# Broadcasting reciprocals with pairs of 64-row matmuls in two PSUM banks, one of them shared with the layer 0 transposes

### What does this kernel compute?

```python
def _cin(inputs, params):          # inputs (512, 40, 32)
    res = inputs
    outs = []
    for wq, wk, wv, cw in params:  # cw: (1, 40 * fields, 200)
        x0_wk = inputs * wk
        x0_wv = inputs * wv
        xi_wq = res * wq
        phi = jnp.einsum('bfk,bgk->bkfg', x0_wk, xi_wq)
        alpha = jax.nn.softmax(phi, axis=2)
        x = alpha * jnp.transpose(x0_wv, (0, 2, 1))[:, :, :, None]
        x = x.reshape(Bb, Kk, -1)
        out = jnp.einsum('bkc,cj->bjk', x, cw[0])
        outs.append(out)
        res = out
    cat = jnp.concatenate(outs, axis=1)
    return cat.sum(axis=-1)
```

### What was edited?

`psB` becomes two banks and `psM` one. `spread` takes, for each of the three parts, two matmuls of 64 rows each: one reads partitions 0 to 63 and writes bank 0 of `psB`, the other reads partitions 64 to 127 and writes bank 1. The sums are written to other partitions so that this holds (`sum_tile`, `bcast_k`), and `normalise` reads both banks. Groups 1 and 2 of layer 0's transposes use bank 1 of `psB`, groups 0 and 3 use `psM`; all four now stand around `ksum(t - 2, 1)`, right behind chunk 3, and the first `spread` of a tile waits for the copy of group 2. Chunks 8 and 9 follow each other in both halves, and ScalarE's `out_copy` comes behind chunk 9. The last stage transposes through banks 1 and 2 of `psA` and sums in bank 0 of `psA` or in `psM`. In the start-up, two orders on ScalarE and GpSimd move.

```diff
...
 NCH0 = -(-C0 // CH0)
-ROUNDS = ((0, 4, 0), (4, 8, 1), (12, 13, 0), (8, 12, 1))
+ROUNDS = ((0, 4, 0), (4, 8, 1), (12, 13, 1), (8, 12, 0))
 PRODUCT0 = (0, 1, 2, 3, 4, 5, 6, 7, 12, 8, 9, 10, 11)
...
+def exp_first(t):
+    return starts(t) and t != -2
+
+
 def pos(n):
     return not isinstance(n, int) or n > 0
+
+
+def sum_tile(ul):
+    return 2 * (ul % 2) + ul // 2
...
         psS = pb("psS", [P, 512])
-        psB = pb("psB", [P, 512])
+        psB = pb("psB", [P, 2, 512])
         psZ = pb("psZ", [P, 512])
-        psM = pb("psM", [P, 2, 512])
+        psM = pb("psM", [P, 512])
+        turn = (psM, psB[:, 1])
...
                     for ul in range(GU):
-                        mm = nc.tensor.matmul(psS[32 * ul:32 * ul + 32, 0:G], ones_f[:, h], E[:, e, fa, ul * G:(ul + 1) * G],
+                        mm = nc.tensor.matmul(psS[32 * sum_tile(ul):32 * sum_tile(ul) + 32, 0:G], ones_f[:, h], E[:, e, fa, ul * G:(ul + 1) * G],
                                               start=h == 0 and fa == 0, stop=h == 1 and fa == FA - 1, skip_group_check=True)
...
                     pe.wait_ge(norm_done, 2 * i + p)
+                if h == 0 and p == 0 and live(t + 4):
+                    pe.wait_ge(misc_used, MISC * (t + 4) + 3)
                 for n in range(3):
...
                     for j in range(2):
-                        mm = nc.tensor.matmul(psB[:, j * G:(j + 1) * G], bck[:, h, 2 * p + j, :], r_part[:, n, :],
-                                              start=n == 0 and j == 0, stop=n == 2, skip_group_check=True)
+                        rows = slice(64 * j, 64 * j + 64)
+                        mm = nc.tensor.matmul(psB[:, j, 0:G], bck[rows, h, 2 * p + j, :], r_part[rows, n, :],
+                                              start=n == 0, stop=n == 2)
                 mm.then_inc(spread_done, 1)
...
                         pe.wait_ge(q_steps, Q_STEPS * (T - 1) + 1)
-                if pos(MISC * T + (0, 0, 1, 2)[j]):
-                    pe.wait_ge(misc_used, MISC * T + (0, 0, 1, 2)[j])
+                if j == 1 and pos(T - 4):
+                    pe.wait_ge(norm_done, 4 * (T - 4))
+                if pos(MISC * T + (0, 0, 2, 1)[j]):
+                    pe.wait_ge(misc_used, MISC * T + (0, 0, 2, 1)[j])
                 lo, hi, bank = ROUNDS[j]
...
                     n = min(CH0, C0 - c * CH0)
-                    mm = nc.tensor.transpose(psM[0:n, bank, (c - lo) * P:(c - lo + 1) * P], arg0[:, s_of[0], c * CH0:c * CH0 + n], ident[:])
+                    mm = nc.tensor.transpose(turn[bank][0:n, (c - lo) * P:(c - lo + 1) * P], arg0[:, s_of[0], c * CH0:c * CH0 + n], ident[:])
                 mm.then_inc(misc_done, 1)
...
             def l0_product(T, c0, c1):
-                pe.wait_ge(misc_used, MISC * T + (4 if c1 > 9 else 3))
+                pe.wait_ge(misc_used, MISC * T + 4)
                 for i in range(c0, c1):
...
                     n = min(CH0, C0 - c * CH0)
-                    mm = nc.tensor.matmul(psM[:, 0, 0:J], y0T[0:n, c, :], cw0_sb[0:n, c, :], start=i == 0, stop=i == NCH0 - 1)
+                    mm = nc.tensor.matmul(psM[:, 0:J], y0T[0:n, c, :], cw0_sb[0:n, c, :], start=i == 0, stop=i == NCH0 - 1)
                 if c1 == NCH0:
...
                 for c in range(4 * r, 4 * r + 4):
-                    mm = nc.tensor.matmul(psA[:, n % 3, 0:J], y0T[0:CH1, (c % 8), :], big[0:CH1, c, :], start=c == 0, stop=c == NCH1 - 1)
+                    mm = nc.tensor.matmul((psA[:, 0] if n % 2 == 0 else psM)[:, 0:J], y0T[0:CH1, (c % 8), :], big[0:CH1, c, :], start=c == 0, stop=c == NCH1 - 1)
                 mm.then_inc(f_mm, 1)
...
                 for c in range(4 * r, 4 * r + 4):
-                    mm = nc.tensor.transpose(psM[0:CH1, r % 2, (c % 4) * P:(c % 4 + 1) * P], zb[:, n % 2, c * CH1:(c + 1) * CH1], ident[:])
+                    mm = nc.tensor.transpose(psA[0:CH1, 1 + r % 2, (c % 4) * P:(c % 4 + 1) * P], zb[:, n % 2, c * CH1:(c + 1) * CH1], ident[:])
                 mm.then_inc(f_tr, 1)
-                if r == 0 and n > 2:
-                    pe.wait_ge(f_out, n - 2)
+                if r == 0 and n > 1:
+                    pe.wait_ge(f_out, n - 1)
                 if r:
...
                             first_rounds(2)
-                        chunks(8)
+                        chunks(8, 9)
                         if live(T):
                             l0_product(T, 11, NCH0)
-                        chunks(9)
...
                             sums(t - 1, 1, (e + 3) % 4)
+                        chunks(3)
+                        if live(T):
+                            l0_transpose(T, 0)
+                            l0_transpose(T, 1)
                         if live(t - 2):
                             ksum(t - 2, 1, s, (e + 1) % 4)
-                        chunks(3, 4, 5)
-                        if live(T):
-                            l0_transpose(T, 0)
-                            l0_transpose(T, 1)
+                        if live(T):
+                            l0_transpose(T, 2)
+                            l0_transpose(T, 3)
+                        chunks(4, 5)
                         if live(t - 1):
...
                         if live(T):
-                            l0_transpose(T, 2)
+                            l0_product(T, 0, 2)
                         chunks(7)
                         if live(T):
-                            l0_transpose(T, 3)
-                        if live(T):
-                            l0_product(T, 0, 2)
-                        chunks(8)
-                        if live(T):
                             l0_product(T, 2, 4)
+                        chunks(8, 9)
                         if live(t - 1):
...
                             first_rounds(1)
-                        chunks(9)
                         if live(T):
...
                 n = min(CH0, C0 - lo * CH0)
-                nc.scalar.copy(y0T[0:n, lo:hi, :].rearrange("p c n -> p (c n)"), psM[0:n, bank, 0:(hi - lo) * P]).then_inc(misc_used, 1)
+                nc.scalar.copy(y0T[0:n, lo:hi, :].rearrange("p c n -> p (c n)"), turn[bank][0:n, 0:(hi - lo) * P]).then_inc(misc_used, 1)
...
                     act.wait_ge(ks_done, T)
-                nc.scalar.copy(o0[:], psM[:, 0, 0:J]).then_inc(misc_used, 1)
+                nc.scalar.copy(o0[:], psM[:, 0:J]).then_inc(misc_used, 1)
...
-                    if h == (0 if starts(t) else 1) and live(t + 4):
+                    if h == (0 if exp_first(t) else 1) and live(t + 4):
                         exp0(t + 4, s)
...
                             q_cast(t + 2, s, 0)
-                        chunks(3, 4)
-                        if live(T):
-                            chunk_copy(T, 0)
-                            chunk_copy(T, 1)
-                        chunks(5)
-                        if live(T):
-                            chunk_copy(T, 2)
-                        chunks(6, 7)
-                        if live(T):
-                            chunk_copy(T, 3)
+                        chunks(3)
+                        if live(T):
+                            for j in range(4):
+                                chunk_copy(T, j)
+                        chunks(4, 5, 6, 7)
                         if s == 1 and live(t + 3):
...
                             a_casts(t + 3, 2)
-                        chunks(3, 4, 5, 6, 7, 8)
+                        chunks(3, 4, 5, 6, 7, 8, 9)
                         if live(T):
                             out_copy(T)
-                        chunks(9)
...
                 nc.scalar.copy(y0T[0:CH1, 4 * (m % 2):4 * (m % 2) + 4, :].rearrange("p c n -> p (c n)"),
-                               psM[0:CH1, m % 2, :]).then_inc(f_cp, 1)
+                               psA[0:CH1, 1 + m % 2, :]).then_inc(f_cp, 1)
...
                     build_v(t, s)
+                if starts(t) and live(t + 5):
+                    args0(t + 5, 1 - s)
                 if live(t + 2):
...
                     q_diff(t + 2, s, 1)
-                if starts(t) and live(t + 5):
-                    args0(t + 5, 1 - s)
                 if live(t + 4) and not starts(t):
...
                 dve.wait_ge(misc_used, MISC * T + 5)
-                v.tensor_tensor(qf[:, 0, :], psM[:, 0, 0:J], w(4, G), ALU.mult).then_inc(q_steps, 1)
+                v.tensor_tensor(qf[:, 0, :], psM[:, 0:J], w(4, G), ALU.mult).then_inc(q_steps, 1)
...
                 x = E[:, e, :, p * 2 * G:(p + 1) * 2 * G]
-                v.tensor_tensor(x, x, psB[:, 0:2 * G].unsqueeze(1).to_broadcast((P, FA, 2 * G)), ALU.mult).then_inc(norm_done, 1)
+                x = x.rearrange("p f (j g) -> p f j g", j=2)
+                v.tensor_tensor(x, x, psB[:, :, 0:G].unsqueeze(1).to_broadcast((P, FA, 2, G)), ALU.mult).then_inc(norm_done, 1)
...
                 dve.wait_ge(f_mm, (n + 1) * NCH1 // 4)
-                v.tensor_copy(zS[:, n // 2, (n % 2) * J:(n % 2 + 1) * J], psA[:, n % 3, 0:J]).then_inc(f_out, 1)
```

(13 more changed lines are left out.)

### Where does the old version spend its time?

One profiled execution on the slowest core, in us unless ns is written; L12 is line 12 of the kernel. 1 busy time (PEld: TensorE's weight loads), 2 busy tenths in 40 slices (PEclk: granted clock), 3 DMA queues, 4 the chain that ended last, 5 costly groups with the idle time before them and its releaser, 6 DMA issues.

```text
span 2700.0 us, 106198 instructions
## 1 busy us (share of the span) xinstructions
PE 2604.8 (96%) x35456; PEld 2185.0 (81%) x35456; DVE 2069.4 (77%) x2577; ACT 1741.3 (64%) x4097; POOL 2086.8 (77%) x1729
## 2 busy tenths in 40 slices
PE   4999999999999999999999999999999999999899
PEld 3788888888888888888888888888888888888689
DVE  6778788788878788887878888887878888887620
ACT  2767666666667666666667666666666666666522
POOL 7788888888888888888888888888888888888100
PEclk8999999999999999999999999999999999999999
DMA  4322222222222222222222222222222222223295
GB/s 138 112 54 58 57 55 58 51 63 49 58 56 56 57 57 58 49 64 51 57 56 57 57 55 58 51 63 50 58 57 56 57 56 59 49 64 90 47 231 111
DMA packets 420895, 178.20 MB, mean 66 GB/s; under 512 B 343152, under 2 KB 419952, under 8 KB 420080
## 3 DMA queue, kind: packets, MB, share of 16 engines
q1 hardware_dynamic: 420848, 177.55, 28.5%
HBM read 96.59 MB, written 80.77 MB: 66 GB/s over the span
## 4 chain that ended last, share of the span: by engine, by line
PE 92%; ACT 3%; DVE 2%; issue 2%; POOL 1%; ACTq 0%; DMA 0%; SPq 0%; POOLq 0%; DVEq 0%
PE psM L426 22%; PE psS L372 17%; PE psA L356 16%; PE psZ L399 13%; PE psB L384 10%; PE psM L418 7%; PE psA L452 3%; PE psZ L404 3%; ACT E L586 2%; PE psS L437 1%; PE psM L467 1%; DVE E L856 1%; POOL arg L703 0%; DVE psS L841 0%; ACT o L603 0%
## 5 line engine op out<-in xcount | busy, mean ns | idle before, releaser
L586 ACT ACTIVATE E<-psA 128x400 f32<-128x400 f32 x2560 | 1170.3, 514 | 788.2 <-PE psA L356 788.0
L856 DVE TENSOR_TENSOR E<-E,psB 128x2000 f32<-128x2000 f32 x512 | 1140.1, 2227 | 263.3 <-PE psB L384 262.9
L356 PE MATMUL psA<-q_st,a_diag 128*128 128x200 bf16 x5120 | 704.7, 252 | 42.3 <-ACT E L586 42.2
L426 PE MATMUL psM<-cw_sb,y0T 124*128 124x200 f32 (+1 forms) x3328 | 743.3, 344 | 0.0
L356 PEld LDWEIGHTS psA<-q_st,a_diag 128*128 128x128 bf16 x5120 | 497.6, 119 | 158.6 <-ACT E L586 73.1
L426 PEld LDWEIGHTS psM<-cw_sb,y0T 124*128 124x128 f32 (+1 forms) x3328 | 534.2, 191 | 15.5
L372 PE MATMUL psS<-E,ones_f 128*32 128x200 f32 x10240 | 485.4, 334 | 0.8 <-ACT E L586 0.8
L737 POOL TENSOR_TENSOR arg<-arg,s 128x1600 f32<-128x1600 f32 x124 | 451.5, 3641 | 9.7
L735 POOL TENSOR_TENSOR arg<-arg,rec 128x1600 f32<-128x1600 f32 x124 | 357.1, 2880 | 98.9 <-DVE rec L814 98.9
L399 PE MATMUL psZ<-E,v_st 128*32 128x200 f32 x8192 | 393.4, 332 | 0.0
L372 PEld LDWEIGHTS psS<-E,ones_f 128*32 128x32 f32 x10240 | 307.4, 109 | 103.1 <-ACT E L586 1.3
(11 more groups left out here) (49 smaller groups left out, 2131.2 us busy)
## 6 DMA issues: line engine op xcount, KB each, us to landing
q_st<-q_parts SPq DMA_DIRECT2D x256, 200.0 KB, 3.6
a_diag<-a_parts SPq DMA_DIRECT2D x2048, 3.8 KB
q_parts<-q_out SPq DMA_DIRECT2D x128, 250.0 KB, 2.0
E<-z_dram SPq DMA_DIRECT2D x64, 250.0 KB, 9.4
q_parts<-q_out SPq DMA_DIRECT2D x128, 100.0 KB, 2.0
z_dram<-zS SPq DMA_DIRECT2D x512, 25.0 KB, 1.5
out<-ks SPq DMA_DIRECT2D x512, 0.8 KB
z_dram<-zS SPq DMA_DIRECT2D x512, 12.5 KB, 1.4
```

Of the source, the lines that this page charges most:

```text
L356: mm = nc.tensor.matmul(psA[:, bank, j * G:(j + 1) * G], a_diag[:, s, u, :, fa], q_st[:, s, u, :], start=True, stop=True)
L426: mm = nc.tensor.matmul(psM[:, 0, 0:J], y0T[0:n, c, :], cw0_sb[0:n, c, :], start=i == 0, stop=i == NCH0 - 1)
L586: nc.scalar.activation(E[:, e, c // 2, (c % 2) * 2 * G:(c % 2 + 1) * 2 * G], psA[:, ARG_BANK[c], 0:2 * G], ACT.Exp).then_inc(exp_done, 1)
L856: v.tensor_tensor(x, x, psB[:, 0:2 * G].unsqueeze(1).to_broadcast((P, FA, 2 * G)), ALU.mult).then_inc(norm_done, 1)
```

### How long did it take before?

| | before |
|---|---|
| median of 3 runs | 2702.81 us (2702.53 to 2705.7) |
| profiled execution, its own time | 2701.74 us |
| its span in the profile | 2700.0 us |
| TensorE matmul (PE) busy | 2604.8 us, 96% |
| weight loads (PEld) busy | 2185.0 us, 81% |
| VectorE (DVE) busy | 2069.4 us, 77% |
| ScalarE (ACT) busy | 1741.3 us, 64% |
| GpSimd (POOL) busy | 2086.8 us, 77% |
| PE's share of the chain that ended last | 92% |
| of it `spread` (psB L384) | 10% |
| `spread` matmuls | 3072, in 512 calls |
| PE idle ahead of `arg_chunk`, released by ACT's exponentials | 42.2 us in 136 waits |

### Did it help?

About level: a run takes 0.38% more time than it did.

The changed kernel takes 2713.3 us (median of 6 runs, 2711.42 to 2715.96) against 2702.67 us of the kernel before, measured beside it: a ratio of 1.0038, 95% interval 1.0025 to 1.0051. It is slower by 0.4%, where 2655 us had been forecast. The span of its profiled execution is 2712.1 us.

A forecast was written before the change was run, and what follows sets the result against it. The prediction took TensorE to bound the steady state, with 128 periods of 19.62 us. A net saving of 0.37 us a period, 47 us in all, gave 2655 us, with a range of 2603 to 2730 us.

The forecast's parts named there:

- The two 64-row matmuls of a pair overlap: In the spreads on TensorE: pairs running side by side cut a spread from 0.51 to 0.26 us, saving 1.0 us a tile.
- Each change of the array's shape: On TensorE: about 0.1 us each, seven new around the spreads and two around the k sums, giving back 0.9 us.
- TensorE's net gain: On TensorE, per period: savings less added costs leave about 0.3 to 0.4 us.
- The loop through GpSimd: From GpSimd's last weighting to the first transposes, 0.39 us slack: holds the period near 19.2 us even with cheap shape changes.
- The new ends of halves: At ScalarE's exponentials: two come earlier, easing the waits by perhaps 0.2 us a period.
- The way to the slower side: On TensorE: pairs do not overlap or shape changes cost 0.2 us; period grows some 0.5 us, 2767 us; slower 0.25.

### Why was the prediction wrong?

The forecast was 2655 us, a gain of 47 us; the changed kernel took 2713.3 us, 10.6 us more than before. A period below is the time from one tile to the next, of which there are 128.

The main cause of the measured 0.4% loss is a loop between the engines that the new order of TensorE's program closed. TensorE's own saving was there. The loop runs from the first layer 0 transposes over the k sums and the other transposes to the first spread, over two normalises and layer 0's softmax sum and reciprocal on VectorE, and over GpSimd's two weighting steps back to the next transposes. In the changed kernel one turn takes 19.53 us and the next 19.92 us, and the period before was 19.61 us. With GpSimd's second weighting step cut from 3.65 to 0.27 us and nothing else changed, the kernel took 2651.4 us instead of 2713.3 us. With two VectorE reductions moved out of the loop and all work kept, it took 2696.1 us.

Point by point:

- **The two 64-row matmuls of a pair overlap, which saves 1.0 us a period: right.** The matmuls of a period at their own pitch went from 18.43 to 17.40 us. With full-width spreads put back into the changed kernel it took 2761.1 us, so in this order of the work the pairs are worth 48 us.
- **Each change of the array's shape costs about 0.1 us, nine new ones 0.9 us: right.** 13 of them stand in a period instead of 4, and they take 1.44 us instead of 0.53 us. The trace has the narrow tiles' exit (0.11 us) in both kernels. The Trainium skill, in "TensorEngine Tiling (Array Packing)", Key Properties, states that changing the tiling mode, and not merely the tile, drains TensorE. The trace agrees in so far as some 0.1 us pass at each new boundary.
- **TensorE's net gain of 0.3 to 0.4 us a period: right as TensorE's own work.** With GpSimd's second weighting step cut short, so that the loop no longer binds, the period was 19.20 us, 0.41 us less than before: 1.03 us less for the matmuls, 0.28 us less of waits and small gaps (0.65 to 0.37 us), and 0.90 us more for changes of shape. The time was 2651.4 us, close to the 2655 us that had been forecast for the changed kernel itself.
- **The loop through GpSimd would hold the period near 19.2 us: wrong, and this step failed.** It was put near 19.2 us, just out of the way of a gain of 0.4 us, and it is 19.73 us on average. That the loop exists was right; its length was read too short. The estimate had been read from one turn, in which GpSimd's weighting ended 0.39 us ahead of the k sums (1317.08 against 1317.47 us). Every second turn also has VectorE's a_bounds in it, two reductions that the pipeline does in every second tile. The GpSimd row of the turn after, in the kernel before, shows it:

```profile
1333.46 3.65 POOL L737 TENSOR_TENSOR arg<-arg,s 128x1600 f32<-128x1600 f32 x1
```

It ends at 1337.11 us, while the k sums behind it start at 1337.08 us:

```profile
1337.08 1.53 PE L399 MATMUL psZ<-E,v_st 128*32 128x200 f32 x32
```

So at the place from which the slack had been counted there were 0.39 us to spare in one turn and none in the next. In the kernel before, the way from the start of the k sums over the two normalises to the end of the weighting is 19.21 us in one turn (1297.87 to 1317.08) and 19.64 us in the next (1317.47 to 1337.11), 19.43 us on average. This is 0.2 us above the 19.2 us of the forecast.

The other 0.3 us are what the changed kernel adds to each turn. Its loop is 4.36 us from transposes to normalise, 14.93 or 15.34 us from there to the end of the weighting, and 0.24 us for the hand-over from GpSimd's last element to TensorE's first transpose. In the kernel before, the first part was 3.97 us, counted from the k sums, to this normalise:

```profile
1321.44 2.23 DVE L856 TENSOR_TENSOR E<-E,psB 128x2000 f32<-128x2000 f32 x1
```

The second part was 15.27 or 15.67 us. So the first part grew by 0.4 us, and the second shrank by 0.34 us, which is the time between the two normalises (3.10 us before, 2.77 us in the changed kernel). The hand-over of 0.24 us had been counted as nothing. The first spread had been put about 0.5 us later behind the sums. With the short weighting step, and so without any wait for GpSimd, it stands 4.18 us behind the place where the sums' matmuls end their pitch (1314.10 less 1309.92), where it was 3.24 us before (1320.71 less 1317.47): 0.94 us later. The normalise behind it is 0.69 us later, since a spread with pairs takes 0.48 us up to the normalise instead of 0.73 us.

- **The new ends of halves, with the last two chunks one behind the other, ease the waits for ScalarE by 0.2 us: right in direction.** TensorE's wait for exponentials ahead of its chunks was 42.2 us in 136 waits and is 4.9 us in the changed kernel, 0.3 us a period. In the changed kernel a wait of 0.47 us a period ahead of the first transposes stands in its place (0.87 and 0.50 us from chunk to transposes, against 0.22 and 0.21 us with the short weighting step).
- **The way to the slower side was named as pairs that do not overlap or a change of shape of 0.2 us: neither came.** The loss came through the term that the forecast used as a floor for the gain.

The new order of TensorE's work around the k sums is expensive also where the loop does not bind. In the kernel before with only this order, the time was 2795.9 us, 94 us more. There TensorE does not wait for GpSimd: its transposes follow their chunk after 0.21 us. It has two more changes of shape (0.22 us a period), and 0.50 us of waits, 0.33 us of them ahead of the second spread, because the transposes that had filled the time of the normalise between two spreads had moved ahead of the first one. In the changed kernel the second spread comes 2.77 us after the first instead of 3.01 us, since the spread itself is shorter. How the 35 us between the order alone and the changed kernel with full-width spreads (2795.9 and 2761.1 us) are divided between the new ends of halves and the shared banks was not tried.

### What carries over to other kernels?

Before work is moved forward on the busiest engine, follow what it needs back through the other engines until it comes round to itself, and add that up over every variant of the loop's turn. In this kernel one of two turns had 0.39 us to spare and the other none. A busy share of 96% on TensorE went with a loop through VectorE and GpSimd that set the pace, so that TensorE's saving outside the loop did not count. The chain that ended last gave it away in the changed kernel, with 56% for TensorE. It did not with the two reductions moved, where it had 84% for TensorE while both turns still ended on GpSimd's weighting. The surer sign was the same gap in every turn ahead of the transposes, right behind GpSimd's last operation. Splitting the array into smaller tiles costs a change of shape on either side, 0.1 us each here, so a group of six short matmuls gained only 0.05 us of its 0.51 us.

### What did the runs show of the hardware?

A short VectorE operation can last as long as a GpSimd operation. With max0, VectorE's four short operations for the maxima of layer 0's softmax, moved to where GpSimd begins its weighting, a `tensor_scalar` of 40 elements a row went from 0.24 to 2.91 us and a `scalar_tensor_tensor` from 0.26 to 3.55 us, each ending within 0.1 us of the GpSimd operation beside it (2.88 and 3.55 us). The kernel took 3644.4 us instead of 2713.3 us. A normalise, whose second input is in PSUM, kept its 2.22 us beside a GpSimd operation that starts at 1822.38 us:

```profile
1821.93 2.22 DVE L863 TENSOR_TENSOR E<-E,psB 128x2000 f32<-128x2000 f32 x1
```

A small reduction keeps its time too. With only the two small reductions moved behind the reciprocal, one of them started inside a GpSimd operation and took 0.23 us, as in the changed kernel:

```profile
1328.33 2.88 POOL L741 TENSOR_TENSOR arg<-arg,rec 128x1600 f32<-128x1600 f32 x1 [1.16 <-DVE rec L820]
```

```profile
1328.39 0.23 DVE L796 TENSOR_REDUCE amn<-a_row 128x80 f32 x1
```

The Trainium skill, in "SBUF — State Buffer", Who interferes with whom, states that VectorE operations with two SBUF inputs, and `tensor_scalar` in its 2-port modes, contend with GpSimd's, that the later one blocks until the first has finished, and that `tensor_reduce` never does on trn2. The two long operations, each of which started behind GpSimd's (the first by 0.01 us, the second by 0.05 us), and the reduction's 0.23 us agree with it.

TensorE's clock fell in a long wait. In the run of 3644.4 us the granted clock was 1.00 from 1810 to 1818 us, then TensorE waited 5.87 us for a normalise, and from 1824.20 to 1828.00 us the granted clock was 0.50, its level of 1.2 GHz. From 1831.04 us on it was 1.00 again.

Two 64-row matmuls that read different halves of the partitions and write different banks cost the pitch of one: 0.087 us for the pair.
